# Graph layer with attention: attention keys in the first stage, gate by tanh, first copies found by the merge, one plain fp32 merge product

**Profiler page.** How to read it: one execution, slowest core, us unless ns; L and a number is a source line. 1 busy time by engine, 2 the same in 40 slices (tenths; PEclk the granted TensorE clock), 3 DMA queues, 4 the chain that set the end, 5 groups by cost and what they waited for, 6 DMA issues and landing times. The chain is left out here.

```text
span 2552.8 us, 43663 instructions
## 1 busy us (share of the span) xinstructions
PE 2016.0 (79%) x10455; PEld 1649.5 (65%) x10455; DVE 1760.8 (69%) x5033; ACT 1476.2 (58%) x2519; POOL 1455.7 (57%) x983
## 2 busy tenths in 40 slices
PE   0048888899998888988978788877879367699978
PEld 0037777777776676776757575756667256488868
DVE  7338777788766666776767575766666266899845
ACT  1126666667776766777776757575757132366513
POOL 3118877778766666776656565756566454055500
PEclk9979999999999999999999999999999688699969
DMA  8798888888776777887768776868676963000012
GB/s 309 294 369 159 159 151 154 155 158 158 144 144 127 135 145 132 148 145 142 144 135 144 139 137 129 159 121 160 120 151 107 238 192 125 0 0 0 1 35 85
DMA packets 330428, 360.53 MB, mean 141 GB/s; under 512 B 35298, under 2 KB 294306, under 8 KB 330169
## 3 DMA queue, kind: packets, MB, share of 16 engines
q0 software_dynamic: 112896, 102.81, 33.1%
q1 hardware_dynamic: 206952, 225.15, 30.1%
q10 hardware_dynamic: 10384, 30.62, 3.1%
HBM read 196.98 MB, written 161.47 MB: 140 GB/s over the span
## 5 line engine op out<-in xcount | busy, mean ns | idle before, releaser
L637 POOL DMA_INDIRECT sums<-summed,out_idx x784 | 1237.2, 1578 | 665.5 <-ACT summed L883 373.8
L693 PE MATMUL bank<-wf,hidT 128*128 128x256 f32 x3136 | 822.1, 392 | 0.0
L693 PEld LDWEIGHTS bank<-wf,hidT 128*128 128x128 f32 x3136 | 560.6, 197 | 57.7
L875 ACT ACTIVATE hidT<-bank,bf 128x512 f32<-128x512 f32 x392 | 269.3, 687 | 387.1 <-PE bank L671 386.1
L1046 DVE TENSOR_TENSOR msg<-bank,gathered 128x512 f32<-128x512 f32 x392 | 270.6, 690 | 314.0 <-PE bank L693 255.2
L681 PE MATMUL bank<-window,spread 128*128 128x256 f32 x784 | 226.2, 371 | 259.0 <-DVE spread L1005 201.5
L1011 DVE TENSOR_TENSOR msg_low<-msg,msg_high 128x512 fp32r<-128x512 f32 x392 | 271.0, 691 | 139.6 <-ACT msg_high L895 133.2
L681 PEld LDWEIGHTS bank<-window,spread 128*128 128x128 f32 x784 | 132.2, 195 | 357.6 <-issue 179.4
L895 ACT ACTIVATE msg_high<-msg 128x512 fp32r<-128x512 f32 x392 | 245.9, 627 | 135.2 <-DVE msg L1046 134.1
L691 PE MATMUL bank<-gnn_bf_halves,ones 128*128 128x256 f32 x784 | 303.9, 388 | 0.0
L902 ACT ACTIVATE gathered<-bank 128x512 f32<-128x512 f32 x392 | 232.6, 593 | 92.6 <-issue 50.8
(11 more groups left out here) (266 smaller groups left out, 3198.9 us busy)
## 6 DMA issues: line engine op xcount, KB each, us to landing
window<-xn_halves SPq DMA_DIRECT2D x392, 128.0 KB
sums<-gate ACTq DMA_DIRECT2D x32, 800.0 KB, 19.9
src_row<-id_rows SPq DMA_DIRECT2D x98, 256.0 KB, 4.1
dst_row<-id_rows SPq DMA_DIRECT2D x196, 128.0 KB
attr<-attr_T SPq DMA_DIRECT2D x588, 40.0 KB
xn_stage<-xn_rows SPq DMA_DIRECT2D x21, 896.0 KB, 7.9
sums<-summed,out_idx POOLq DMA_INDIRECT x784, 5.2
res<-sums SPq DMA_DIRECT2D x14, 896.0 KB, 9.6
```

Source lines behind the costliest of these rows:

```text
L637: nc.gpsimd.indirect_dma_start(g.sums_dram[k], bass.IndirectOffsetOnAxis(ap=out_idx[:, ET * c + t:ET * c + t + 1], axis=0), summed[c % 2][ ...
L693: mm = T.matmul(out, hidT[:, j // 2, f, ds((2 * (j % 2) + t) * P, P)], g.wf2[:, f, :], start=False, stop=f == CB - 1)
L875: A.activation(hidT[:, h, f, :], hps[:], ACT.Silu, bias=g.bf1[:, f:f + 1]).then_inc(hid_ready, 1)
```

**Starting point.**

| | before |
|---|---|
| device time, median of 3 (lowest to highest) | 2557.84 us (2551.3 to 2559.78) |
| profiled execution, its own time | 2554.57 us |
| span of that execution | 2552.8 us |
| PE matmul busy | 2016.0 us, 79% |
| DVE busy | 1760.8 us, 69% |
| ACT busy | 1476.2 us, 58% |
| POOL busy | 1455.7 us, 57% |
| mean granted TensorE clock | 0.937 of full |
| bytes moved by DMA | 360.53 MB |

**Task.**

```python
xn = layernorm(x)
# graph branch: edge_index = (src, dst); row = src, col = dst
filt = silu(edge_attr @ Wf1 + bf1) @ Wf2 + bf2
agg = segment_sum(xn[dst] * filt, src)          # sum of messages per source row
h = silu(agg @ Wu1 + bu1) @ Wu2 + bu2           # then batch norm over the rows
gnn = xn + batchnorm(h)
# mixing branch: linear attention, 8 heads of 32
q, k, v = split(xn @ Wqkv)
k = softmax(k, over the 6,250 rows)
context = k^T v per head
out = q @ context
gate = sigmoid(gelu((layernorm(xn) * ln_g + ln_b) @ Wg1 + bg1) @ Wg2 + bg2)
mix = out * gate @ Wproj + bproj
x = x + gnn + mix
x = x + slice_attention(layernorm(x))
```

**Change tried.**

`first_layernorm` becomes `opening`. It normalises x in place, seven tiles at a time, stores only the split rows, and does there what the first two passes did in the loop: transposing xn, the key products, a running maximum, the exponentials (rescaled when the maximum grows), the gram matrix, and the context and query weights. The loop keeps one attention pass. The gate's layernorm is folded into a factor per row (`r2`), and sigmoid becomes tanh of half the argument, with the factor 0.5 in the head mask. The rows added to the output come from x by a scale and shift per row. The merge is one fp32 product: messages are not split, and a column more carries weights falling by powers of two, whose sum tells whether a row is the source's first in its tile (`out_rows`); `rank` is gone. The clearing of the tables is moved: two are used for the first five chunks (before, for one).

```diff
-FIRST_CHUNKS = 1
+FIRST_CHUNKS = 5
+FIRST_EXP = 127 + HALF_RANGE
+X_PARTS = (0, 1, 3, 5)
...
+def opening(nc, sem, sb, g):
...
+            def k_product(k):                                  # TensorE, group k
+                for j in range(4):
+                    h, f = j // CB, j % CB
+                    pe.wait_ge(xT_ready, 4 * k + (2 if h == 0 else 4))
+                    if k:
+                        pe.wait_ge(e_ready, 4 * (k - 1) + j + 1)
+                    for b in range(CB):
+                        mm = T.matmul(kps[j][:, 0:HC], g.wqkv[:, b, ds(C + f * P, P)],
+                                      g.xT[:, b, ds(k * GC + h * HC, HC)], start=b == 0, stop=b == CB - 1)
+                    mm.then_inc(k_made, 1)
...
+            for k in range(NG):
+                turn_x(k)
+                if k:
+                    turn_e(k - 1)
+                k_product(k)
+                if k:
+                    gram_group(k - 1)
...
+            for k in range(NG):                                # ScalarE
+                if k:
+                    expo(k - 1)
+                copy_xT(k)
+                high_half(k)
+                if k + 2 < NG:
+                    root(k + 2)
+            expo(NG - 1)
...
+            for k in range(NG):                                # VectorE
+                if k >= 2:
+                    add_group(k - 2)
+                if k + 2 < NG:
+                    row_stats(k + 2)
+                if k + 1 < NG:
+                    normalise(k + 1)
+                if k:
+                    copy_e(k - 1)
+                maxima(k)
...
+PLACES = 4 * 14
+AT_HIDDEN = (6, 8)
+AT_SUM = (12, 13, 14, 15)
+AT_GATE = (24, 28, 32, 36)
+AT_QUERY = (26, 30, 34, 38)
+AT_PROJ = (42, 45, 48, 51)
...
             def merge(c, p, j):
-                pe.wait_ge(low_ready, PAIRS * c + j + 1)
+                pe.wait_ge(msg_ready, PAIRS * c + j + 1)
...
-                    for k, half in enumerate((msg_high, msg_low)):
-                        mm = T.matmul(sps[:, ds(t * C, C)], same[:, p, 2 * j + t, :], half[:, j % 2, t, :],
-                                      start=k == 0, stop=k == 1)
+                    mm = T.matmul(sps[:, t, 0:XW], same[:, p, 2 * j + t, :], msg[:, j % 2, t, :],
+                                  start=True, stop=True)
...
+                    A.activation(gate[:, f, ds(h * HC, HC)], bankK[:, 0:HC], ACT.Tanh, scale=0.5,
+                                 bias=g.bg2h[:, f:f + 1]).then_inc(k_free, 1)
...
+            def out_rows(c, p, j):
+                dve.wait_ge(sum_ready, PAIRS * c + j + 1)
+                here = ds(c * ET + 2 * j, 2)
+                V.scalar_tensor_tensor(out=redirect[:, j % 2, :], in0=summed[p][:, ds(2 * j, 2), C], scalar=g.first_limit[:, 0:1],
+                                       in1=g.to_trash[:, here], op0=ALU.is_gt, op1=ALU.mult).then_inc(redirected, 1)
+                dve.wait_ge(redirected, PAIRS * c + j + 1)
+                V.tensor_tensor(out_idx[:, here], redirect[:, j % 2, :], g.src_f[:, here], ALU.add).then_inc(out_ready, 1)
...
-                V.tensor_scalar(same[:, p, t, :], row, col, None, ALU.is_equal)
-                op = V.scalar_tensor_tensor(out=rank_scr[:, t, :], in0=row, scalar=col, in1=g.earlier[:],
-                                            op0=ALU.is_equal, op1=ALU.mult, accum_out=rank[:, t:t + 1])
+                V.tensor_tensor(same[:, p, 2 * j:2 * j + 2, :], src_row[:, p, ds(j * PC, PC)].rearrange("p (t n) -> p t n", n=P),
+                                g.src_f[:, ds(c * ET + 2 * j, 2)].unsqueeze(2).to_broadcast([P, 2, P]),
+                                ALU.is_equal).then_inc(same_ready, 1)
```

More of the change, by code:

```diff
@@ new lines, in row_moments @@
+def row_moments(nc, dve, m, var, t0, n, step, base):
+    half = lambda k: m.raw[:, ds(t0, n), k]
+    cut = lambda b: b[:, ds(t0, n)]
+    s, d, q = (m.tmp[:, k, ds(t0, n)] for k in range(3))
+    nc.vector.tensor_tensor(s, half(1), half(4), ALU.add).then_inc(step, 1)
+    nc.vector.tensor_tensor(d, half(1), half(4), ALU.subtract).then_inc(step, 1)
+    nc.vector.tensor_tensor(q, half(2), half(5), ALU.add).then_inc(step, 1)
+    dve.wait_ge(step, base + 3)
+    nc.vector.tensor_scalar(cut(m.mean), s, 0.5, None, ALU.mult).then_inc(step, 1)
+    nc.vector.scalar_tensor_tensor(out=d, in0=d, scalar=0.25, in1=d, op0=ALU.mult,
+                                   op1=ALU.mult).then_inc(step, 1)
+    dve.wait_ge(step, base + 5)
+    nc.vector.scalar_tensor_tensor(out=cut(var), in0=q, scalar=1.0 / C, in1=d, op0=ALU.mult,
+                                   op1=ALU.add).then_inc(step, 1)
+    dve.wait_ge(step, base + 6)
+    nc.vector.tensor_scalar(cut(m.rstd), cut(var), EPS, None, ALU.add).then_inc(step, 1)
@@ new lines, in _ @@
+            G.iota(trash_i[:], pattern=[[0, 1]], base=TRASH, channel_multiplier=1).then_inc(filled, 1)
+            G.iota(g.first_w[:].bitcast(I32), pattern=[[0, 1]], base=FIRST_EXP << 23,
+                   channel_multiplier=-(1 << 23)).then_inc(filled, 1)
+            for k in range(2):
+                pool.wait_ge(ids_in, 32)
+                G.tensor_copy(ids16[k], ids[k]).then_inc(filled, 1)
+            for k in range(NG):
+                pool.wait_ge(high_ready, k + 1)
+                G.tensor_tensor(halves[k % 2][:, :, 1, :], x[:, rows_in(k), :],
+                                halves[k % 2][:, :, 0, :].bitcast(F32), ALU.subtract).then_inc(low_ready, 1)
@@ new lines, in _, with root, copy_xT @@
+            act.wait_ge(filled, FILL_IDS)
+            for k in range(2):
+                act.dma_start(g.ids16_dram[:, k * EC:(k + 1) * EC], ids16[k]).then_inc(ids_out, 16)
+            def root(k):
+                act.wait_ge(step, MOMENT_STEPS * (k + 1))
+                here = m.rstd[:, rows_in(k)]
+                A.activation(here, here, ACT.Sqrt).then_inc(std_ready, 1)
+            def copy_xT(k):
+                for n in range(4):
+                    act.wait_ge(turned, 4 * k + n + 1)
+                    tiles = pair_tiles(n)
+                    A.activation(
+                        g.xT[:, :, ds(k * GC + n * 2 * P, len(tiles) * P)].rearrange("p f (t n) -> p f t n", n=P),
+                        turn[n % 2][:, 0:len(tiles) * C].rearrange("p (t f n) -> p f t n", f=CB, n=P),
+                        ACT.Copy).then_inc(xT_ready, 1)
@@ new lines, in _ @@
+            root(0)
+            act.wait_ge(win_step, WIN_ENDS)
+            with nc.allow_non_contiguous_dma(reason="four hundred numbers"):
+                act.dma_start(g.ends_dram.rearrange("k (c t) -> c k t", t=PAIRS), extremes[:]).then_inc(rows_out, 16)
+            root(1)
+            act.wait_ge(rows_out, 16)
+            act.dma_start(ends_all[:].rearrange("p k n -> p (k n)"),
+                          g.ends_dram.rearrange("(a k) n -> a (k n)", a=1).to_broadcast([P, 2 * NW])).then_inc(ends_in, 16)
@@ new lines, in _ @@
+            act.wait_ge(ids_out, 32)
+            for k in range(NG):
+                if k == 1:
+                    act.wait_ge(cols_ready, 1)
+                    act.wait_ge(win_turned, 1)
+                if k:
[5 more added lines that the diff above has]
+            expo(NG - 1)
+            act.wait_ge(r2_step, 3)
+            A.activation(var2[:], var2[:], ACT.Sqrt).then_inc(spread_ab, 1)
@@ L255, in normalise @@
[L255 to L262, removed]
@@ L264, in _ @@
-            for k in range(len(parts)):
-                gather_stats(k)
-                if k:
[L267 to L275, removed]
+            V = nc.vector
@@ new lines, in row_stats, with normalise @@
+            def row_stats(k):
+                if k in X_PARTS:
+                    part = X_PARTS.index(k)
+                    dve.wait_ge(x_in[part], 32 if part == 3 else 16)
+                for t in range(k * GT, (k + 1) * GT):
+                    V.bn_stats(m.raw[:, t, :], x[:, t, :]).then_inc(stats, 1)
+                dve.wait_ge(stats, (k + 1) * GT)
+                row_moments(nc, dve, m, var, k * GT, GT, step, MOMENT_STEPS * k)
+            def normalise(k):
+                here = m.rstd[:, rows_in(k)]
+                dve.wait_ge(std_ready, k + 1)
+                V.reciprocal(here, here).then_inc(rstd_ready, 1)
+                dve.wait_ge(rstd_ready, k + 1)
+                for t in range(k * GT, (k + 1) * GT):
+                    V.tensor_scalar(x[:, t, :], x[:, t, :], m.mean[:, t:t + 1], m.rstd[:, t:t + 1],
+                                    ALU.subtract, ALU.mult).then_inc(xn_ready, 1)
@@ new lines, in copy_e @@
+            def copy_e(k):
+                for n in range(4):
+                    dve.wait_ge(e_turned, 4 * k + n + 1)
+                    if k:
+                        dve.wait_ge(gram_made, k)
+                    tiles = pair_tiles(n)
+                    if k == NG - 1 and n == 3:
+                        V.tensor_copy(e_node[0:TAIL, GT - 1, :], kps[n][0:TAIL, 0:C]).then_inc(e_ready, 1)
+                    else:
```

(174 more changed lines are left out.)

864 lines of the change are left out of this document (347 added, 517 removed).

**Outcome.** Faster: a run takes 5.8% less time than it did.

| | before | after |
|---|---|---|
| device time, median of 4 runs each | 2556.4 us | 2409.42 us (2407.91 to 2409.74) |
| ratio to before, 95% interval | | 0.9425 (0.9408 to 0.9443) |
| span of the profiled execution | 2552.8 us | 2407.7 us |
| first message in the loop | 134.9 us | 227.2 us |
| last message | 1984.3 us | 1836.5 us |

The loop over the pairs of edge tiles lost 240 us, the first stage (all before the first message) took 92 us more, the rest is as it was. From the page of the kernel after: busy time and count of each engine, then two lines in 40 slices of the span.

The account below looks back on a forecast made before the run. TensorE (3.75 us) and GpSimd (3.77 us per pair) bound the new loop. Loop minus 237 us, first stage plus 35, tables plus 10, nothing after the loop: minus 192 us, so 2,365 us, range 2,280 to 2,470 us.

Parts of the forecast that it names:

- the first stage at 200 us: Before the first message: transfers hold it about 165 us; with 126 us of TensorE work in a chain, 200 us, plus 35.
- the loop at 1,588 us: The loop over 392 pairs of edge tiles after the change, at 4.05 us per pair: minus 237 us.
- 10 us more for the tables: Scatter tables: two instead of four serve five chunks, plus 10 us.
- the loop before, put at 1,825 us: The three passes over pairs of edge tiles in the kernel before, taken as about 1,825 us.
- 4.19, 4.68 and 5.10 us per pair: What a pair of edge tiles needs in the first, second and third pass of the kernel before.
- The loop at 4.05 us per pair: New loop: TensorE 3.75 us, GpSimd 3.77, VectorE and ScalarE 2.3 each; with imperfect overlap, 4.05 us per pair.
- imperfect overlap: In the new loop, what raises TensorE's 3.75 us and GpSimd's 3.77 us per pair to 4.05 us.
- gate, query and projection work: Attention work remaining in the loop, 0.34 us per pair, while key and context products of about 0.57 us leave.
- The dearer merge: In the loop on TensorE: the fp32 merge costs 0.86 us per pair instead of 0.48 us, plus 0.38 us.
- The chain message, high half, low half, merge: In the old loop, named among what lifts time per pair above the two engines' work; no size of its own.
- reloads and table loads: In the old loop, reloads of normalised rows and table loads, named among what lifts time per pair; no separate size.
- The way to a slower kernel: Loop: fp32 merges drop TensorE's clock to 0.8, 3.75 us become 4.7 per pair, 2,620 us; chance of slower 0.06.

**Why the prediction of 2,365 us was nearly right, and where it missed 44 us.**

The prediction was a time of 2,365 us with a range of 2,280 to 2,470 us; measured are 2,409 us. In its terms: it put the first stage at 200 us, and it took 227 us; it put the loop at 1,588 us and 10 us more for the tables, and it took 1,609 us; the other 6 of the 44 us lie behind the loop and in rounding. As a difference to the kernel before, the first stage was put at plus 35 us and took plus 92 us, the loop was put at minus 227 us with the tables and took minus 240 us. So the first stage is the term that was mis-sized, and the loop hid 13 us of it. Part of that is luck: the loop before, put at 1,825 us, measures 1,849 us, and the prediction's own 4.19, 4.68 and 5.10 us per pair add up to 1,850 us.

**The main cause.** The kernel is faster because the key work of the attention left the loop over the edges for the first stage, together with what hung on it, and because x is loaded well before its use in the pass that stayed. Neither the new merge nor the new way to find first copies has a part in it. With the old merge and the old count of first copies put back into the new schedule the kernel took 2,394.6 us, 10 to 15 us less than with the new ones. In the kernel before, the store of the result and the load of x moved forward in a group (the load by three slots) gave 61 us (2,491.0 us), and the trace of the kernel after has no wait for x in its loop. Between these two kernels, which do nearly the same work on messages, lie 96 us: the loop shrinks from 1,784 to 1,593 us, and the first stage, which now holds maxima, exponentials and gram matrix, ends 93 us later. In that loop TensorE is busy for 181 us less (1,378 us in place of 1,559 us), ScalarE for 184 us less and VectorE for 55 us less. The gate by tanh is part of the 96 us; alone in the kernel before it gave 12 us. The reloads of normalised rows and the gate's layernorm, which left the loop with the keys, were not taken apart from them: that the keys themselves are most of it is argued from the busy times, not shown.

**The loop at 4.05 us per pair: right in size, partly by luck.** The prediction counted TensorE at 3.75 us and GpSimd at 3.77 us per pair, and added 0.30 us for imperfect overlap. The trace shows 4.06 us per pair in the middle of the loop (740 to 1,260 us), of which TensorE is busy for 3.85 us. So the work was put 0.10 us too low and what comes on top 0.09 us too high, as 0.21 us are left; that these cancel is luck. One part put too low can be named: the gate, query and projection work that stayed, put at 0.34 us per pair, measures 0.44 us (173 us over 392 pairs). VectorE and ScalarE, put at 2.3 us each, are busy for 2.20 and 2.23 us. The start of the loop is slower: 21 pairs in its first 100 us, 4.8 us each, and 17 in the next 73 us, 4.3 us each. Against 4.06 us the first 21 lose 15 us, an estimate from these rows, where 10 us had been put for two tables that serve five chunks. In these 173 us ScalarE waits 42.7 us and GpSimd 50.7 us for scatters to land; no run has changed the number of tables, so that the tables are the reason is argued.

**The dearer merge: right in its cost.** The prediction said that the fp32 product costs TensorE 0.38 us per pair more. TensorE is busy for 3.85 us per pair with it and for 3.48 us with the halves put back, in 740 to 1,260 us. In time it is worth far less than the 149 us that this makes over 392 pairs, and either way. In the old loop the exchange gained 26 us, where it took 0.69 us of work per pair from VectorE and 0.63 us from ScalarE; in the new loop it costs 12 to 16 us, as putting the halves back shows. Another limit is near: with the halves back GpSimd issues 302 scatters in 600 us at 1.87 us each, 94% of the stretch. That GpSimd is the next limit is read from the trace; no run has taken a scatter away.

**The chain message, high half, low half, merge: named as a cost of the old loop, and no such cost in the new one.** With the halves back it stands in the new loop without harm: TensorE waits for the low half for 1 us in 600. In the old loop the products waited for it for 7 us in 600. What the halves took from the old loop was more likely the time of VectorE and ScalarE; no run has split the two.

**What was missed in the old loop.** Of what made its pairs about 5 us in the third pass, the prediction named reloads and table loads, but not this: in each group VectorE's add to the rows of the result waited up to 10 us for x. As every engine has one fixed order, all stood still. The prediction compared the measured old loop with counted work for the new one, so the wait was inside the difference. That the new kernel would be free of it was taken for granted; it holds, as no wait for x is left.

**The first stage: the term that was mis-sized.** The prediction took 165 us before and 200 us after. The first message comes at 134.9 us before (the second at 165.4 us) and at 227.2 us after, 27 us later than forecast, most of the 44 us. Two things show in the trace. VectorE's first copy waits 33.0 us for the small filter weights, which are issued at 27.4 us, behind the loads of x, and share a semaphore with the indices; waited for separately, they give 25 us, and the kernel takes 2,384.5 us. And a group takes 25 us, not the 18 us of TensorE's work that the prediction counted. The work was right: TensorE is busy for 17.2 us of 25.0. The rest is waits. ScalarE waits for the maxima (63.7 us in six groups), then TensorE waits for VectorE's copy of the turned exponentials (26.5 us in four groups), which stands behind VectorE's normalising of the next rows of x. That step took 5.9 to 6.0 us in the four groups in which GpSimd's subtraction of the low halves (4 us) ran beside it, and 2.35 us in the three in which it did not. TensorE's wait was 7.6 to 9.6 us in three groups behind a step of 5.9 or 6.0 us, and 0.64 us in one behind a step of 2.35 us. No run has changed this order. The gram products of two groups, 25 us apart, and what lies between:

```profile
131.77 6.21 PE L337 MATMUL bank<-x_rows_a,e_node 128*128 128x256 f32 x28
...
133.21 0.20 ACT L426 ACTIVATE fade<-fade_log 128x2 f32<-128x2 f32 x1 [15.31 <-DVE fade_log L506]
...
142.33 3.96 POOL L286 TENSOR_TENSOR xn_halves<-x_rows_a,xn_halves 128x1792 fp32r<-128x1792 f32 x1 [23.22 <-ACT xn_halves L418]
142.44 5.93 DVE L475 TENSOR_SCALAR x_rows_a<-x_rows_a,mom_mean,mom_rstd 128x256 f32<-128x256 f32 x7
...
148.29 1.27 DVE L487 COPY e_node<-bank 128x512 f32<-128x512 f32 x2
149.12 4.79 PE L313 MATMUL bank<-xT,wqkv 128*128 128x448 f32 x8 [7.56 <-DVE e_node L487]
...
156.75 6.21 PE L337 MATMUL bank<-x_rows_a,e_node 128*128 128x256 f32 x28
...
164.09 2.35 DVE L475 TENSOR_SCALAR x_rows_a<-x_rows_a,mom_mean,mom_rstd 128x256 f32<-128x256 f32 x7
...
167.18 3.25 PE L313 MATMUL bank<-xT,wqkv 128*128 128x448 f32 x8 [0.64 <-DVE e_node L487]
```

**The way to a slower kernel did not come about.** It was a clock falling to 0.8 of full under more fp32 work. TensorE was busy for 95% of the new loop and 85% of the old, and the mean granted clock was 0.99 in the new and 0.96 in the old. Where the trace shows it fall, TensorE had stood still: in the kernel before it stood for 9 us, until 1,545 us, waiting for x behind VectorE. The clock was then 0.50, the lower level of 1.2 GHz, for 6 us, and 1.00 after that (the columns are busy time and count of TensorE, its weight loads, VectorE, ScalarE and GpSimd, then clock, DMA share and GB/s).

```profile
1545.00:1551.00 6.00, 5.75 (x17) 4.81 (x17) 3.38 (x13) 4.34 (x7) 3.12 (x2) 0.50 0.41 100
1551.00:1560.00 9.00, 7.95 (x38) 5.69 (x38) 5.83 (x20) 7.76 (x13) 5.21 (x4) 1.00 0.57 89
```

The Trainium skill, "TensorE: Matmul & The Clock Gate", section "HAM oscillation — how this bites in real kernels", describes a kernel in which a wait for a transfer after each burst of products sends the engine back to its lower clock every time. The trace agrees in the group shown: 0.50 behind a wait of 9.65 us for x.

**What to carry to other kernels.**

When two of five engines are taken for over nine tenths of a loop, cutting a third one's work may give nothing. With the old merge in the new loop, leaving out the count of first copies took 46 us of VectorE's work in 600 us, and the time stayed (2,394.6 and 2,393.1 us). Look first for a wait in which all engines stand still together, as here for x in the groups of the third pass: moving its load forward gave 61 us in the kernel before, where the whole change gave 147 us. Give a small late transfer a semaphore of its own (25 us here), or a first stage starts when the slowest of its inputs is there.

**What the runs showed of the hardware.**

A switch of table on ScalarE took 1,283 ns in every record. The filter's Silu stands between the instructions of the gate. With sigmoid each change from Silu to the gate and back had a load; with tanh it has none, only Gelu still has: 20 loads instead of 60 in 600 us. First the kernel before, with sigmoid, then the same with tanh; `hidT` is the Silu:

```profile
1323.69 0.68 ACT L875 ACTIVATE hidT<-bank,bf 128x512 f32<-128x512 f32 x1
...
1326.00 1.28 ACT L967 ACT_TABLE_LOAD   x1
1327.30 0.64 ACT L967 ACTIVATE gate<-bank,bg 128x448 f32<-128x448 f32 x1
...
1328.76 1.28 ACT L875 ACT_TABLE_LOAD   x1 [0.34 <-PE bank L693]
```
```profile
1322.18 0.69 ACT L875 ACTIVATE hidT<-bank,bf 128x512 f32<-128x512 f32 x1
...
1323.77 0.64 ACT L967 ACTIVATE gate<-bank,bg2h 128x448 f32<-128x448 f32 x1
...
1325.53 0.69 ACT L875 ACTIVATE hidT<-bank,bf 128x512 f32<-128x512 f32 x1 [0.64 <-PE bank L671]
```

The Trainium skill, "ScalarE: Activation LUTs", section "What ACT_TABLE_LOAD costs", has the same 1,283 ns, and names a further time to drain for each switch, which no row here shows apart. In the kernel before, 72 us of ScalarE's work less was worth 12 us.

VectorE's normalising of seven tiles of x, in the first stage of the kernel after, took 2.35 us in three of seven groups and 5.9 to 6.0 us in the four in which GpSimd's subtraction over 128 x 1,792 values ran at the same time.
